# Attention kernel: TensorE's order within a chunk, weighted sum and exponents exchanged

### What does this kernel compute?

```python
def _gat_head(h, node_adj, edge_adj, W, a):
    hW = h @ W
    hp = (node_adj > 0).astype(hW.dtype) @ hW
    hm = (node_adj < 0).astype(hW.dtype) @ hW
    e_plus = jax.nn.leaky_relu(jnp.concatenate([hp, hm], axis=1) @ a, ALPHA)[:, 0]
    ...
    att = jnp.where(edge_adj > 0, e_plus[None, :], NEG_INF)
    ...
    att = jax.nn.softmax(att, axis=1)
    return att * edge_adj @ hW
...
edge_support = _gat_head(...)  # for each of 3 heads, summed and divided by 3
```

### What does the change do?

In each chunk TensorE now runs the weighted sum of chunk q ahead of the exponents of chunk q+3. The transposes of the next tile's maxima (`turn_max`) stay at the end of chunk 6. No instruction is added or removed, and no wait is changed.

```diff
                             def body(t, u, left):
                                 for q in range(Q):
+                                    weighted_sum(t, u, q)
                                     if q + BANKS < Q:
                                         exponents(t, u, q + BANKS)
                                     elif left:
                                         exponents(t + 1, 1 - u, q + BANKS - Q)
-                                    weighted_sum(t, u, q)
                                     if q == 6 and left:
                                         turn_max(t + 1, 1 - u)
```

### Where does the old version spend its time?

The page is one execution under the profiler, slowest core; times in us unless marked ns, Lnnn a source line. Parts: engine busy times, 40 slices in busy tenths (PEclk is TensorE's granted clock), DMA queues, the critical chain, the costliest instruction groups (busy, mean ns, idle before and its releaser), DMA issues. The chain is left out here.

```text
span 2827.5 us, 56772 instructions
## 1 busy us (share of the span) xinstructions
PE 2530.8 (90%) x23757; PEld 2480.2 (88%) x23757; DVE 1574.9 (56%) x2030; ACT 1315.4 (47%) x1471; POOL 734.8 (26%) x748
## 2 busy tenths in 40 slices
PE   4889899995449999999999997499999997999997
PEld 4789889995449999999999996499999987999997
DVE  5884322333779999999999983833333342000001
ACT  4763120001268888888888872355555541000000
POOL 2552000000276766676667620000000000000000
PEclk8999999997879999999999998799999998999999
DMA  9695456753223434343343313043444325877774
GB/s 375 229 336 216 160 201 261 265 210 133 119 102 141 166 135 155 146 158 143 148 153 151 151 63 104 32 186 143 148 148 148 144 100 204 297 292 287 292 293 172
DMA packets 54058, 516.52 MB, mean 183 GB/s; under 512 B 6048, under 2 KB 15808, under 8 KB 23744
## 3 DMA queue, kind: packets, MB, share of 16 engines
q1 hardware_dynamic: 53616, 514.91, 48.4%
q10 hardware_dynamic: 336, 0.15, 0.0%
HBM read 506.50 MB, written 8.54 MB: 182 GB/s over the span
## 5 line engine op out<-in xcount | busy, mean ns | idle before, releaser
L1132 PE MATMUL banks<-hW,wgt 128*128 128x128 f32 x6144 | 769.7, 279 | 0.0
L1132 PEld LDWEIGHTS banks<-hW,wgt 128*128 128x128 f32 x6144 | 717.2, 192 | 0.0
L1223 POOL TENSOR_SCALAR row<-row 128x1024 f32<-128x1024 f32 x128 | 462.7, 3631 | 116.6 <-POOLq L919 106.6
L1067 DVE SCALAR_TENSOR_TENSOR wgt<-banks,at 128x1024 f32<-128x1024 f32 x384 | 451.5, 1212 | 27.7 <-ACT banks L1196 27.5
L1049 DVE CUSTOM_DVE_ANT_0 score<-row,ebc 128x4096 f32<-128x4096 f32 x96 | 424.9, 4428 | 6.7 <-ACT score L1172 6.7
L1196 ACT ACTIVATE banks<-banks 128x1024 f32<-128x1024 f32 x384 | 382.1, 1007 | 99.4 <-PE banks L1122 95.7
L1172 ACT ACTIVATE score<-score,stats 128x4096 f32<-128x4096 f32 x96 | 355.5, 3704 | 26.9 <-DVE stats L1049 26.9
L1620 DVE TENSOR_TENSOR wgt<-expd,blk 128x1024 f32<-128x1024 f32 x128 | 156.7, 1225 | 296.1 <-ACT expd L1601 296.1
L1122 PE MATMUL banks<-mrow,prow 128*128 128x128 bf16 x3072 | 235.9, 220 | 28.0 <-DVE wgt L1067 27.5
L1568 PE MATMUL banks<-x_ones,wgt 128*128 128x129 f32 x2048 | 257.9, 278 | 3.3 <-DVE wgt L1620 3.3
L1557 PE MATMUL banks<-xhT 128*128 (+1 forms) x2048 | 249.2, 275 | 0.9 <-PEq L1483 0.9
(11 more groups left out here) (263 smaller groups left out, 2546.3 us busy)
## 6 DMA issues: line engine op xcount, KB each, us to landing
blk<-in_adjT_blk_dram SPq DMA_DIRECT2D x64, 2048.0 KB, 7.5
row<-in_adj_dram SPq DMA_DIRECT2D x32, 2048.0 KB, 9.2
at<-in_adjT_blk_dram SPq DMA_DIRECT2D x32, 2048.0 KB, 7.6
blk<-in_adj_cols_dram SPq DMA_DIRECT2D x32, 2048.0 KB, 7.5
ebc<-in_adjT_blk_dram SPq DMA_DIRECT2D x27, 2048.0 KB, 7.5
at_block<-in_adjT_blk_dram SPq DMA_DIRECT2D x18, 2048.0 KB, 7.7
ring_last<-in_adjT_blk_dram SPq DMA_DIRECT2D x8, 2048.0 KB, 7.5
row<-in_adjT_blk_dram SPq DMA_DIRECT2D x7, 2048.0 KB, 8.8
```

Of the source, the lines that this page charges most:

```text
L1067: nc.vector.scalar_tensor_tensor(out=wgt[q % WGT][:, :], in0=ps[:, 2 * (q % BANKS):2 * (q % BANKS) + 2, :] .rearrange("p a c -> p (a c)"), ...
L1132: last = nc.tensor.matmul(ps[:, 6 + u, h * D:(h + 1) * D], wgt[q % WGT][:, k * P:(k + 1) * P], hW[:, (j * HEADS + h) * D:(j * HEADS + h + ...
L1223: nc.gpsimd.tensor_scalar(piece, piece, 0.0, None, ALU.is_equal).then_inc(s_mask, 1)
```

### How fast was the old version?

| what | value |
|---|---|
| device time, median of 3 | 2831.66 us (2829.93 to 2831.71) |
| the profiled execution | 2829.36 us, span 2827.5 us, granted clock 0.953 |
| busy in the span: TensorE, VectorE, ScalarE, GpSimd | 2530.8, 1574.9, 1315.4, 734.8 us |
| exponents' matmuls (L1122), first and last start | 802.0 and 1714.3 us |
| busy in 1000 to 1300 us: TensorE, VectorE, ScalarE, GpSimd | 293.86, 291.79, 251.92, 206.45 us |
| granted clock in 1000 to 1300 us | 1.00 |

### What was expected?

With TensorE and VectorE nearly full, a cycle through both was to set the pace: 10.47 us against 9.30, 90 x 1.17 or about 105 us, less a few us for the first tiles, giving 2935 us, range 2905 to 2962.

### Did it help?

New time over old: 1.0313, so slower.

The kernel takes 2919.1 us (median of four runs, 2918.48 to 2923.49) against 2831.68 us before: the ratio is 1.0313, with a 95% interval of 1.0295 to 1.033, so it is slower by 87.4 us. The profiled execution after took 2923.49 us, with a span of 2921.7 us; the span before was 2827.5 us.

A forecast was written before the change was run, and what follows sets the result against it.

The forecast's parts named there:

- The ring's length: Attention, end of chunk 4's `weigh` to that of chunk 8's: 10.47 us after the change, against 9.30 on average before.
- Where it binds: Chunk right after a row of scores: 0.4 us slack, exceeded by some 1.4 us; TensorE waits over 1 us per head.
- The size: Scores in 30 tiles, three each: 90 x 1.17 us, about 105 us lost; forecast 2935 us.
- The first tiles: First tiles of the attention, which already wait: a few us taken off the loss.
- The last tiles: Last tiles of the attention, without scores: should not change.
- The rival: Handovers hide the weighted sum; only ScalarE's short waits at tile ends go; time near 2830 us; within 0.2% given 0.04.

### Why was the prediction right, and where its terms were off?

**The main cause.** The attention got slower by 87.4 us because the weighted sum, put ahead, lengthens a ring that turns once per head, that is once in four chunks: `weigh` (VectorE's multiplication) of the head's first chunk, TensorE's weighted sum of it, the exponents three chunks ahead, ScalarE's exponential, `weigh` of the head's last chunk, one row of scores on VectorE, and `weigh` of the next head's first chunk. With the change a turn takes 10.33 to 10.65 us in the trace, and VectorE stands idle 1.17 to 1.29 us in it ahead of the last chunk of the head. Three runs put the cause there and nowhere else. With the exchange made at only the first chunk of each head the kernel took 2919.6 us against 2834.25 for the kernel before on that chip, the whole loss. With it made at the nine other chunks of a tile, and GpSimd's masks moved earlier, it took 2813.52 us, the same as the old order with those masks (2813.11 us). With half of the weighted sum ahead of the exponents a turn took 9.44 us, shorter than 10.33 by 0.89, half of the 1.78 us that the whole weighted sum puts in.

**The ring's length: right.** The prediction added it from rows of the trace before, 0.24 + 1.78 + 0.76 + 1.01 us up to the head's last `weigh`, 1.17 for that, 4.34 for the scores and 1.17 for the next: 10.47 us. Measured, 10.44 on average. In detail, TensorE starts the weighted sum 0.05 us after `weigh` ends and not 0.24, since it already stands waiting; the 1.78, 0.76 and 1.01 us came out as read; and in one head of three the scores took 4.73 us and not 4.42, beside a mask of GpSimd. These two errors work against each other, so that 10.47 and 10.44 lie so close is partly luck.

**Where it binds: right.** The prediction named the chunk after a row of scores, with 0.4 us of slack, and expected TensorE to wait over a microsecond once a head: in 780 us there were 75 waits of the weighted sums, 76.9 us in all, about one to each turn: 1.0 us on average.

**The size: the pace before was read too fast.** The prediction forecast 2935 us and got 2919.1. It multiplied 90 heads by 10.47 less 9.30 us, 105 us. The 9.30 came from counting 43 chunks in a stretch of 100 us, which holds no whole number of the pattern that repeats every two tiles. Over the pattern the pace before was 56.80 / 6 = 9.47 us, so the term is 90 x (10.44 - 9.47) = 87 us. The pace was that slow because in every second tile VectorE waited 1.64 us for a mask (GpSimd masks each row of the adjacency before VectorE scores it), and its clearing of a diagonal took 1.14 us beside a mask instead of 0.27; with the longer ring the masks come in time, and both go. Moving the masks earlier in the kernel before shows the price: 2813.11 us against 2834.25 on the same chip. With the masks earlier in both, the change costs 108 us, near the sum of 105. That is chance as well: the 9.30 of the cut window happens to lie near the 9.2 us that a turn took on average in the run with the old order and the earlier masks.

**The first tiles: a step that missed.** The prediction took a few us off for them, as they already wait. They lose too: the trace has 14.08 us from the last scores of the second tile to the first of the third before, and 17.51 us after. The last tiles, which compute no scores, were expected to stay as they were: from the last scores' start to the last weighted sum it is 59.7 us before and 59.5 us after.

**The rival: its gain came and was worth nothing.** The prediction's way to the other side was that only ScalarE's waits for a tile's last weighted sum would go. They went, 34.1 us in 32 waits becoming 4.4 us in one, but the time did not stay near 2830 us. With the masks earlier and the nine chunks exchanged, a tile's last among them, those waits, 23.6 us from 900 to 1600 us in the old order with the same masks, are gone too, and the time is the same (2813.52 and 2813.11 us): ScalarE did not set the pace.

**What the idle gap means.** A gap of 1.17 us came back at each head on an engine that was nearly full before. The Trainium skill says in Perfetto Trace Analysis, Optimization Strategy, that consistent bubbles on the engine that should be saturated can mean that SBUF or PSUM ran out for the next tile. The trace agrees in part. The exponents three ahead may only be written when the same `weigh` has emptied their banks, and the bubble stands at the one chunk of four whose lead of three chunks does not hold a row of scores, so that VectorE reaches it soonest. But the kernel before has the same buffers and no such wait from 900 to 1600 us, so here the order made the gap. Whether another pair of banks would close it was not tried.

### What carries over to other kernels?

Where two engines hand work back and forth through a few buffers, add up the ring (from a buffer's release through all that must happen in program order until its next release) and compare it with the pace, turn by turn: the ring is a floor under each turn, not a cost per instruction, and a swap of two instructions that share a wait may lengthen it by the whole first one. Put first what others wait for; here the exponents feed two more engines and the weighted sum almost none. And take a pace from whole periods of the pattern: a window that cuts it gave 9.30 where 9.47 was true.

### What did the runs show of the hardware that was not expected?

GpSimd's masks and VectorE's scores hold each other up, and the one that started first goes on. In the trace before, GpSimd:

```profile
1312.25 6.79 POOL L1223 TENSOR_SCALAR row<-row 128x1024 f32<-128x1024 f32 x1
1319.12 0.26 POOL L1252 TENSOR_SCALAR stats<-stats 128x3 f32<-128x3 f32 x1
1319.45 8.55 POOL L1223 TENSOR_SCALAR row<-row 128x1024 f32<-128x1024 f32 x2
```

and VectorE beside it, which had a row of scores in flight from 1311.99 to 1316.40 too; the last of these lines holds the price:

```profile
1320.97 4.42 DVE L1049 CUSTOM_DVE_ANT_0 score<-row,ebc 128x4096 f32<-128x4096 f32 x1
...
1328.17 0.29 DVE L1038 TENSOR_TENSOR row<-row,ident 128x128 f32 x1 [1.64 <-POOL row L1223]
```

A mask takes 2.78 us in the median. The one that starts at 1312.25, when the scores are already running, ends at 1319.04, 2.64 us after the scores do at 1316.40, so nearly all of its work lies behind them. The second of the two in the 8.55 us ends at 1328.00, 2.61 us after the scores of 1320.97 do. That lateness makes the 1.64 us that VectorE then waits. The other way round, with the change, two masks that start ahead of the scores take 5.52 us, undisturbed, and the scores of 1306.72 take 4.73 us; GpSimd after:

```profile
1303.39 5.52 POOL L1223 TENSOR_SCALAR row<-row 128x1024 f32<-128x1024 f32 x2
```

The Trainium skill says in SBUF — State Buffer, Who interferes with whom, that a VectorE instruction with two SBUF inputs contends with a GpSimd instruction that reads SBUF, that one with at most one SBUF input, outside the 2-port modes, does not, and that the order of issue decides who is held. Its section Summary: rules for kernel authors adds that the second to issue is blocked fully until the first finishes. These rows agree on the first three: the scores read two tiles of SBUF, and beside `weigh`, which reads PSUM and one tile of SBUF, masks keep their 2.78 us. On the last they agree for GpSimd only, and there the measurement decides. The second of the two masks that were ahead runs from 1306.14 to 1308.91. It ends 2.19 us into the scores of 1306.72, and the scores lost 0.31 us by it (4.73 against 4.42), not 2.19. So VectorE was held until 0.89 us after the mask's start. With half of the weighted sum ahead, a row of scores began 0.28 us after a mask's start (1303.97) and lost 0.62 us, which makes 0.90. And in the trace before, the scores of 1320.97 began 1.52 us after the mask of 1319.45 and lost nothing (4.42 us). The diagonal's clearing before, begun 0.04 us after a mask's start, took 1.14 us instead of 0.27: 0.91. An estimate from these rows is that a mask of 2.78 us holds such a VectorE instruction only in its first 0.9 us or so.

This contention is how a change of TensorE's order moved GpSimd's masks: in the rows above, the second mask of a pair starts 0.26 us behind the scores before and 0.58 us ahead of them after. It is also why moving one small sum on GpSimd was worth 21 us in the kernel before.
